# Last group of a graph network's second layer: bias in the product, low parts and residuals on VectorE, sides on GpSimd

**Trace summary.** One profiled execution on the slowest core, in us unless ns is written; L12 is line 12 of the kernel. 1 busy time (PEld: TensorE's weight loads), 2 busy tenths in 40 slices (PEclk: granted clock), 3 DMA queues, 4 the chain that ended last, 5 costly groups with the idle time before them and its releaser, 6 DMA issues. The chain is left out here.

```text
span 350.3 us, 5271 instructions; the slowest of 8 cores (348.9 to 350.3 us)
## 1 busy us (share of the span) xinstructions
PE 329.6 (94%) x1893; PEld 304.5 (87%) x1893; DVE 268.9 (77%) x572; ACT 168.7 (48%) x329; POOL 214.6 (61%) x252
## 2 busy tenths in 40 slices
PE   7999999999999999999999999799999999998860
PEld 7889889889889889889888889798989999997860
DVE  4778766657557667847778778839999889999997
ACT  1536464545348344447462595574407606716120
POOL 4025462503820993805976525459958998998984
PEclk9999999999999999999999999999999999999995
DMA  7973360100760000176000570041263000250213
GB/s 174 259 196 108 92 209 3 38 22 3 127 138 1 0 2 0 42 191 200 27 1 2 159 196 21 0 122 30 91 183 119 18 14 1 93 180 0 92 67 113
DMA packets 27338, 29.19 MB, mean 83 GB/s; under 512 B 1328, under 2 KB 27056, under 8 KB 27312
## 3 DMA queue, kind: packets, MB, share of 16 engines
q1 hardware_dynamic: 27168, 28.65, 29.2%
q10 hardware_dynamic: 144, 0.20, 0.2%
HBM read 23.34 MB, written 5.51 MB: 82 GB/s over the span
## 5 line engine op out<-in xcount | busy, mean ns | idle before, releaser
L641 DVE TENSOR_TENSOR pt_lo<-pp,pt_hi 128x512 fp32r<-128x512 f32 x48 | 32.6, 685 | 29.4 <-ACT pt_hi L458 29.3
L911 POOL TENSOR_TENSOR val_lo<-val,val_hi 128x384 fp32r<-128x384 f32 x31 | 30.2, 983 | 37.0 <-ACT val_hi L465 36.4
L458 ACT CAST pt_hi<-pp 128x512 fp32r<-128x512 f32 x48 | 28.1, 586 | 50.5 <-PE pp L356 50.5
L1228 PE MATMUL l_pq<-kept_w_hi,ht_split 128*128 128x384 f32 x144 | 49.3, 342 | 1.1 <-DVE l_val L1398 1.1
L1229 PE MATMUL l_pq<-kept_w_lo,ht_split 128*128 128x384 f32 x144 | 48.4, 336 | 0.0
L1230 PE MATMUL l_pq<-kept_w_hi,ht_split 128*128 128x384 f32 x144 | 48.4, 336 | 0.0
L1699 POOL TENSOR_TENSOR l_val_lo<-l_val,l_val_hi 128x384 fp32r<-128x384 f32 x32 | 32.6, 1043 | 2.6 <-ACT l_val_hi L1305 2.6
L465 ACT CAST val_hi<-val 128x384 fp32r<-128x384 f32 x32 | 16.1, 513 | 32.7 <-DVE val L654 32.5
L1228 PEld LDWEIGHTS l_pq<-kept_w_hi,ht_split 128*128 128x128 f32 x144 | 27.1, 188 | 2.4 <-DVE l_val L1398 2.4
L1229 PEld LDWEIGHTS l_pq<-kept_w_lo,ht_split 128*128 128x128 f32 x144 | 27.1, 188 | 0.0
L1230 PEld LDWEIGHTS l_pq<-kept_w_hi,ht_split 128*128 128x128 f32 x144 | 27.1, 188 | 0.0
(11 more groups left out here) (232 smaller groups left out, 1056.9 us busy)
## 6 DMA issues: line engine op xcount, KB each, us to landing
xres<-in_x SPq DMA_DIRECT2D x4, 768.0 KB, 6.6
xin<-x_scratch SPq DMA_DIRECT2D x4, 768.0 KB, 7.1
xin<-in_x SPq DMA_DIRECT2D x3, 768.0 KB, 10.2
x_scratch<-xres SPq DMA_DIRECT2D x3, 768.0 KB, 3.8
adj_tr<-in_adj_t SPq DMA_DIRECT2D x8, 256.0 KB, 5.7
adj_n<-in_adj SPq DMA_DIRECT2D x8, 256.0 KB, 7.7
l_xres<-x_scratch SPq DMA_DIRECT2D x2, 768.0 KB, 7.9
out<-l_xres SPq DMA_DIRECT2D x2, 768.0 KB, 4.2
```

Source lines behind the costliest of these rows:

```text
L458: act.copy(pt_hi[:, m, w, :], bank[:]).then_inc(pt_hi_ready[s], 1)
L641: dve.tensor_tensor(pt_lo[:, m, w, :], bank[:], pt_hi[:, m, w, :].bitcast(F32), ALU.subtract).then_inc(empty, 1)
L911: pool.tensor_tensor(val_lo[:, i, 0:H], val[:, i, :], val_hi[:, i, 0:H].bitcast(F32), ALU.subtract).then_inc(val_lo_ready[s], 1)
L1228: pe.matmul(out_ap, l_hi, r_hi, start=(n == 0), stop=False)
```

**Old kernel.**

| what | value |
|---|---|
| time, median of 3 runs | 352.05 us (351.77 to 352.09) |
| the profiled execution: time, span of the slowest core | 351.98 us, 350.3 us |
| spans of the 8 cores | 348.9 to 350.3 us |
| granted clock of the cores | 0.982 to 0.990 |
| TensorE busy | 329.6 us (94%), 1893 instructions |
| VectorE busy | 268.9 us (77%), 572 instructions |
| ScalarE busy | 168.7 us (48%), 329 instructions |
| GpSimd busy | 214.6 us (61%), 252 instructions |
| chain that ended last, share of the span | DVE 15%, PE 11%, issue 3% |

**Task.**

```python
h = jnp.maximum(_layernorm(x, axis=-1), 0.0)
u = jnp.einsum('bld,bmd->blm', h, h) / jnp.sqrt(d)
delta = softmax(u) * adjacency
attn = delta / (jnp.sum(delta, axis=2, keepdims=True) + 1e-10)
h_left  = jnp.einsum('bld,ed->ble', h, W_left) + b_left
h_self  = jnp.einsum('bld,ed->ble', h, W_self) + b_self
h_right = jnp.einsum('bld,ed->ble', h, W_right) + b_right
attn_left  = jnp.where(j > i, attn, 0.0)
attn_right = jnp.where(j < i, attn, 0.0)
ctx = attn_left @ h_left + diag(attn)[..., None] * h_self + attn_right @ h_right
mu, var = mean(ctx), mean(square(ctx - mu))
o = (ctx - mu) / jnp.sqrt(var + 1e-12) * gamma + beta
x = x + relu(o)
```

**Change tried.** In the last group alone:

- The bias of left, right and own values comes from one more matmul per value, ones against rows that hold the high part of the biases in row 0 and the low part in row 32. ScalarE and VectorE fill these rows in layer 0, ahead of the last group's first products.
- ScalarE casts the high parts straight from PSUM and copies the own values out; VectorE takes the low parts from PSUM, where GpSimd took them from SBUF before.
- VectorE masks the exponentials once, with the adjacency itself, in two halves of two graphs, and takes the low part of that; GpSimd picks the left side, the right side and the diagonal with affine selects. ScalarE sums the diagonal.
- VectorE does all residuals; ScalarE and GpSimd did three of them before.
- The third context goes ahead of the last own values.
- Two semaphores of weight loads in layer 0 are given up: weights 3 to 5 wait for all three loads.

```diff
-            return (w_loaded[n - 1], 16) if n < 6 else (w_loaded[n - 4], 32)
+            if n < KC:
+                return w_loaded[n - 1], 16
+            if n < 2 * KC:
+                return w_loaded[2], 16 * KC
+            return w_loaded[n - 2 * KC], 32 if n < 2 * KC + 2 else 16 * (KC + 1)
...
+                    act.wait_ge(l1_consts_loaded, 16 * (len(l1_consts) + 1))
+                    act.wait_ge(rows_step, 1)
+                    for row in (slice(0, 1), slice(LOW_ROW, LOW_ROW + 1)):
+                        high = act.copy(kept["bias_rows"][row], kept["l1_consts"][0][row])
+                    high.then_inc(rows_high, 1)
...
+            def bias_rows():
+                low = slice(LOW_ROW, LOW_ROW + 1)
+                dve.wait_ge(rows_high, 1)
+                dve.tensor_tensor(kept["bias_rows"][low], kept["l1_consts"][0][low], kept["bias_rows"][low].bitcast(F32), ALU.subtract)
+            bias_rows()
...
-            for i in range(G):
+            for i in range(G - 1):
                 order += [("val", w, i) for w in (LEFT, RIGHT, SELF)]
                 if i >= 1:
                     order.append(("ctx", i - 1))
-            return order + [("ctx", G - 1)]
+            return order + [("val", LEFT, G - 1), ("val", RIGHT, G - 1), ("ctx", G - 2), ("val", SELF, G - 1), ("ctx", G - 1)]
...
+        HALF = (slice(0, G // 2), slice(G // 2, G))
+        ea, ea_hi, ea_lo = et[:, LEFT], m_lr[:, LEFT].bitcast(F32R), m_lr[:, RIGHT].bitcast(F32R)
...
-            def split_product(out_ap, pairs):
+            def split_product(out_ap, pairs, first=True):
                 last = len(pairs) - 1
                 for n, ((l_hi, l_lo), (r_hi, r_lo)) in enumerate(pairs):
-                    pe.matmul(out_ap, l_hi, r_hi, start=(n == 0), stop=False)
+                    pe.matmul(out_ap, l_hi, r_hi, start=(first and n == 0), stop=False)
...
+                if t == groups - 1:
+                    pe.matmul(bank[:, 0:H], kept["ones"][:], kept["bias_rows"][:, w, :], start=True, stop=False)
                 split_product(bank[:, 0:H], [
                     ((ht_hi[:, k, cut], ht_lo[:, k, cut]), (w_hi[w][:, k, :], w_lo[w][:, k, :]))
-                    for k in range(KC)]).then_inc(full, 1)
+                    for k in range(KC)], t < groups - 1).then_inc(full, 1)
...
+                else:
+                    pe.wait_ge(sides_ready, i // 2 + 1)
+                    for w in (LEFT, RIGHT):
+                        _, _, lowered, use = bank_of(("val", w, i), table)
+                        pe.wait_ge(lowered, use)
...
+            def last_iteration(t):
+                table = jobs(t)
+                def exponentials(part):
+                    for i in range(HALF[part].start, HALF[part].stop):
+                        _, _, summed, use = bank_of(("u", part), table)
+                        act.wait_ge(summed, use)
+                        ex = act.activation(e[:, i, :], e[:, i, :], ACT.Exp, scale=SCALE, accum_out=z_sum[:, t % 2, i:i + 1])
+                    ex.then_inc(e_ready, 1)
+                def last_high(w, i):
+                    bank, full, _, use = bank_of(("val", w, i), table)
+                    act.wait_ge(full, use)
+                    act.copy(val_hi[w][:, i, 0:H], bank[:, 0:H]).then_inc(val_hi_ready, 1)
+                def own_out(i):
+                    bank, full, empty, use = bank_of(("val", SELF, i), table)
+                    act.wait_ge(full, use)
+                    act.copy(own[:, i, 0:H], bank[:, 0:H]).then_inc(empty, 1)
+                def edges_high(part):
+                    act.wait_ge(et_masked, t + part + 1)
+                    act.copy(ea_hi[:, HALF[part]], ea[:, HALF[part]]).then_inc(et_hi_ready, 1)
+                def diagonals(part):
+                    act.wait_ge(diag_picked, part + 1)
+                    for i in range(HALF[part].start, HALF[part].stop):
+                        summed = act.activation(e_diag[:, i, :], e_diag[:, i, :], ACT.Copy, accum_out=diag[:, i:i + 1])
+                    summed.then_inc(diag_ready, 1)
+                def before_centre(i):
+                    act.wait_ge(inv_ready[END], t)
+                    act.activation(zc[(t - 1) % 2][:, i, 0:H], c[(t - 1) % 2][:, i, 0:H], ACT.Identity, scale=inv[END][:, 3, i:i + 1],
+                                   bias=inv[END][:, 2, i:i + 1]).then_inc(z_ready[END], 1)
+                crosses(table)
+                last_high(LEFT, 0)
+                exponentials(0)
+                last_high(RIGHT, 0)
+                exponentials(1)
+                edges_high(0)
+                act.wait_ge(out_ready, t - 2)
+                before_centre(0)
+                edges_high(1)
+                own_out(0)
+                last_high(LEFT, 1)
+                before_centre(1)
+                diagonals(0)
+                last_high(RIGHT, 1)
+                own_out(1)
+                last_high(LEFT, 2)
+                before_centre(2)
+                last_high(RIGHT, 2)
+                own_out(2)
+                diagonals(1)
+                last_high(LEFT, 3)
+                before_centre(3)
+                last_high(RIGHT, 3)
+                own_out(3)
...
+                def last_low(w, i):
+                    bank, _, empty, _ = bank_of(("val", w, i), table)
+                    dve.wait_ge(val_hi_ready, val_step(t, w, i))
+                    dve.tensor_tensor(val_lo[w][:, i, 0:H], bank[:, 0:H], val_hi[w][:, i, 0:H].bitcast(F32),
+                                      ALU.subtract).then_inc(empty, 1)
+                def edges(part):
+                    dve.wait_ge(e_ready, t + part + 1)
+                    dve.tensor_tensor(ea[:, HALF[part]], e[:, HALF[part]], adj_tr[:, HALF[part]], ALU.mult).then_inc(et_masked, 1)
+                def edges_low(part):
+                    dve.wait_ge(et_hi_ready, t + part + 1)
+                    dve.tensor_tensor(ea_lo[:, HALF[part]], ea[:, HALF[part]], ea_hi[:, HALF[part]].bitcast(F32),
+                                      ALU.subtract).then_inc(et_lo_ready, 1)
...
                 moments(END, t - 1, c[(t - 1) % 2])
-                value_out(LEFT, 0, table)
                 sum_scores(t, table)
-                value_out(RIGHT, 0, table)
-                masked(t, table)
-                diagonal(t)
-                value_out(SELF, 0, table)
-                context_low(t)
+                last_low(LEFT, 0)
+                dve.wait_ge(adj_loaded, 16 * groups)
+                edges(0)
+                last_low(RIGHT, 0)
+                edges_low(0)
+                edges(1)
+                residual(t - 2)
+                edges_low(1)
+                last_low(LEFT, 1)
+                last_low(RIGHT, 1)
+                before_residual(0)
+                dve.wait_ge(inv_ready[END], t)
                 dve.wait_ge(diag_ready, t + 1)
-                for i in range(1, G):
-                    if i < G - 1:
-                        for w in (LEFT, RIGHT):
-                            value_out(w, i, table)
-                        if i == 1:
-                            residual(t - 2)
-                        else:
-                            before_residual(i - 1)
-                        value_out(SELF, i, table)
-                        before_residual(0 if i == 1 else i)
-                    else:
-                        last_end(0)
-                        value_out(SELF, i, table)
-                        last_end(1)
-                    context_out(t, i - 1, table)
-                    if i == G - 2:
-                        value_out(LEFT, G - 1, table)
-                    last_variance(i - 1)
-                    if i == G - 2:
-                        value_out(RIGHT, G - 1, table)
-                    last_centre(i - 1)
-                context_out(t, G - 1, table)
-                last_variance(G - 1)
-                last_end(G - 2)
-                last_centre(G - 1)
-                last_residual(G - 2)
-                last_end(G - 1)
-                last_residual(G - 1)
+                context_out(t, 0, table)
+                last_variance(0)
+                last_centre(0)
+                last_low(LEFT, 2)
+                before_residual(1)
+                last_end(0)
+                last_low(RIGHT, 2)
+                last_residual(0)
+                context_out(t, 1, table)
+                last_variance(1)
+                before_residual(2)
+                last_low(LEFT, 3)
+                last_centre(1)
+                last_end(1)
+                last_low(RIGHT, 3)
+                dve.wait_ge(diag_ready, t + 2)
+                context_out(t, 2, table)
+                last_variance(2)
+                last_residual(1)
+                last_centre(2)
+                context_out(t, 3, table)
+                last_variance(3)
+                last_end(2)
+                last_centre(3)
+                last_residual(2)
+                last_end(3)
+                before_residual(3)
```

(113 more changed lines are left out.)

1 line of the change is left out of this document (removed).

**Forecast.** The prediction took VectorE to bound the last group of layer 1: 352.05 us less 4.5 us of VectorE work plus 0.5 us for the rows of biases gives 348.0 us, range 346.2 to 350.6 us.

**Effect.** Change in run time: -0.86%.

The changed kernel took 349.02 us (median), beside 351.91 us for the kernel before in the same comparison: a ratio of 0.9914, 95% interval 0.9900 to 0.9927. One of the changed kernel's four runs (381.69 us) was slow, with one die's granted clock at 0.82, and the ratio leaves it out. So about 3 us went, within the forecast range and 1 us short of the forecast value.

The account below looks back on a forecast made before the run.

Parts of the forecast that it names:

- VectorE bounds the last group, and its work there is on the path: Last group of layer 1: VectorE shows almost no idle time from 310 us, ends at 347.9 us, and holds TensorE back.
- VectorE's removed work, 6.2 less 1.7 us, is the gain of 4.5 us: Last group: own values, diagonal and cheaper masking and low part save 6.2 us on VectorE; three added residuals cost 1.7 us.
- GpSimd's relief comes on top, unpriced: Last group: GpSimd loses the low parts and some additions, so VectorE is disturbed less; no size given.
- All of it lies on the path: Last group: the whole 4.5 us saved on VectorE shortens the kernel, since VectorE ran there without gaps.
- Twelve bias products cost 2.3 us, paid by TensorE's waits and the earlier third context: Last group, TensorE: twelve products at 0.19 us make 2.3 us, against shrinking bank waits and one context fewer at the end.
- TensorE ends near 337 us again, and VectorE follows it closely: End of the last group: TensorE expected to finish near 337 us as before, with VectorE closely behind.
- The rows of biases cost 0.5 us: Layer 0: three operations on 1152 elements a partition, under 2 us each, with an estimated 0.5 us on the path.
- The shared semaphore of three weight loads could cost over 5 us: Layer 0, strongest way to slower: weights 3 to 5 wait for all loads, row copies precede casts; 353.5 us; slower 0.10.

**Why the prediction was right in its range, and where it missed.**

The main cause of the outcome: the last group of layer 1 became 4.1 us shorter (36.83 to 32.72 us from the end of the third group to VectorE's last instruction), since VectorE was relieved both of work and of disturbance by GpSimd, and 1.05 us of it was spent in layer 0, where filling the rows of biases makes TensorE stand. The stretch of layer 0 from TensorE's last transposes to its first product that waits for the low part of the last exponentials took 36.13 us instead of 35.08 us, and without filling the rows it took 35.08 us again. 4.1 less 1.05 is the 3 us measured. With VectorE's right mask and diagonals and GpSimd's eight subtractions left out of the kernel before, its last group became 3.5 us shorter, most of the 4.1 us.

- *VectorE bounds the last group, and its work there is on the path.* Right for the kernel before: it was busy for 16.75 of 17.22 us up to the first context's output and 19.03 of 19.58 us behind it, though the chain that ended last ran through TensorE's products from 331.37 to 337.39 us. TensorE was not held back by VectorE alone: ahead of two contexts it stood 0.32 and 1.09 us, until just after GpSimd's low part of the graph was done. In the changed kernel, copying the own values on VectorE again cost 1.2 us for four copies of 0.55 us, one of them in a gap.
- *VectorE's removed work, 6.2 less 1.7 us, is the gain of 4.5 us.* The sum came out near (4.1 us), which was luck, as its account did not hold. This is the step that failed: the prices were taken from rows in which GpSimd had already slowed VectorE, and were put down to the work. The second mask stood at 1.5 us; in the kernel before with GpSimd's eight subtractions (the low parts of the last group's values) left out it takes 0.69 us. In that run the second mask, the low part of the masked exponentials and the diagonals together cost 2.0 us less, with the same work, so 2.0 of the 6.2 us were not the work's. Leaving out those subtractions alone, with all of VectorE's work in place, took 2.6 us off the last group; leaving out VectorE's right mask and diagonals alone took off 1.4 us, and both 3.5 us.
- *GpSimd's relief comes on top, unpriced.* It was named in one sentence and priced at nothing, and the eight subtractions alone, at 2.6 us, were the larger of the two parts that were taken out alone.
- *All of it lies on the path.* Not after the change: VectorE's busy time up to the first context's output fell by 5.4 us, the stretch by 3.8 us. There VectorE now waits for ScalarE's cast (1.29 us), which is late because ScalarE first waits 0.85 us for GpSimd's pick of the diagonal, and for GpSimd's addition (0.44 us), and TensorE has no gap. Without the bias products the stretch became only 0.24 us shorter, as GpSimd's chain ends at nearly the same time; with one GpSimd addition less as well, another 0.71 us.
- *Twelve bias products cost 2.3 us, paid by TensorE's waits and the earlier third context.* Without them the last group was 0.26 us shorter. With the third context last again it was 0.17 us longer, so that the order is worth that much; the time, 348.99 us, does not show it beside 349.02 us.
- *TensorE ends near 337 us again, and VectorE follows it closely.* TensorE ended its last own values at about 337.5 us and its last context at 339.15 us; VectorE ended 5.8 us behind that, at 344.97 us.
- *The rows of biases cost 0.5 us.* A term of the sum that was too small by half: 1.05 us. Two ScalarE casts, together 2.32 us, stand ahead of the cast of a product, and VectorE's subtraction of 1.35 us ahead of the one that empties TensorE's bank, so that only part of them was hidden.
- *The shared semaphore of three weight loads could cost over 5 us.* At about 190 us the cores stand at 190.52 us before and 190.57 us after on average. One core of eight shows a new gap of 0.77 us of TensorE at 46 us, which ends with VectorE's low part of a product there; whether it comes from the shared wait was not tried.

The Trainium skill's page "SBUF — State Buffer", section "Who interferes with whom", says that a VectorE instruction with two inputs in SBUF contends with a GpSimd instruction that reads SBUF, while one with at most one such input, outside its two-port modes, does not. The rows agree: the second mask, the low part and the residual over 1536 elements, with two SBUF inputs, fell from 1505, 1610 and 2607 ns to 685, 1214 and 1748 ns once GpSimd's subtractions were out, and the bias addition, with one input in PSUM, took 543 ns before and 544 ns then.

What stays open: how the last 0.6 us of the 4.1 comes about. It is what is left of gains and costs (casts straight from PSUM, own values on ScalarE, the halved masks, three more residuals on VectorE); none of these was tried alone in the kernel before.

**What to carry to other kernels.**

Before pricing an operation that is to be removed, compare its row with the same shape elsewhere: a 128x512 product at 1505 ns beside its twin at 692 ns is being slowed, and the time may be had by moving the other engine's work instead. When one engine is relieved, look which wait comes next: here 5.4 us less of VectorE's busy time was worth 3.8 us, since GpSimd and TensorE were close behind. Preparation work for a late stage is not free because its engine has idle time on average: two casts and a subtraction on one partition, ahead of those that TensorE's banks wait for, cost 1.05 us of 349.

**What the runs showed of the hardware.**

- GpSimd and VectorE slow each other's operations, the smallest too. In the changed kernel a VectorE operation on 128x1 took 0.89 us beside a GpSimd multiplication and ended when that did (327.16 and 327.15 us); the same operation of the later graphs took 0.20 us. Of the 0.89 us, 0.81 lie on the chain that ended last. The other way, a GpSimd addition on 128x384 of 1.0 us took 2.5 us beside VectorE's residual over 1536 elements, in the kernel before with GpSimd's eight subtractions left out.
- A ScalarE cast of 1152 elements on a single partition took 1.16 us, as long as the cast of weights with 1152 elements on all 128 partitions (1.16 us).
- GpSimd's pick over 128x256 took 0.40 us at its shortest and 1.92 us beside VectorE's long residual, in the changed kernel.
